# A dense MLP split in two places: first layer at the end of its own sequence, second layer inside the next sequence's attention loop

### What is the reference?

```python
xn = _layernorm(x)                                  # input of both branches
# branch 1, for each of the 4 sequences
y = _layernorm(xn) * ln1_g + ln1_b
attn = windowed_attention(y @ W_qkv) @ W_O + b_O    # 16 heads, windows of 32
u, g = split(y @ W_ug + b_ug); g = sigmoid(g)
states = scan(A, y @ B_w + u)                       # along the tokens
x2 = xn + g * attn + (1 - g) * (states @ C_w)
h = _layernorm(x2) * ln2_g + ln2_b
out1 = x2 + gelu(h @ mlp_W1 + mlp_b1) @ mlp_W2 + mlp_b2     # 128 -> 512 -> 128
# branch 2, all 2048 tokens
out2 = layernorm(top2_weighted(expert_mlp_e(xn)))   # 8 experts, 128 -> 512 -> 128
return x + out1 + out2
```

### What does the change do?

For sequences 0 and 1 the first MLP layer with its GELUs comes right behind place 9 of their own sequence (banks GA, GB, GC, GB), and the second layer is issued in four chunks inside the attention loop of the following sequence, after the scores of steps 1, 2, 8 and 9, into bank EO, which the expert tiles use outside the loop. Its result is added to the accumulator by VectorE right after the loop. Sequence 2 keeps both layers in sequence 3, as sequence 3 keeps its own. `PLAN` moves one expert step of sequences 0 and 1 from place 11 to place 7. The projections at the start of `attend` wait for the GELUs that read the banks, and the places where bank OV and EO come free are moved.

```diff
--- before.py
+++ after.py
@@ -69,10 +69,11 @@
 RING = 6
 STEPS = 12
 AHEAD = 2
-PLAN = ((0, 0, 0, 0, 3, 2, 2, 1, 1, 1, 1, 1),
-        (1, 1, 1, 1, 1, 1, 1, 1, 1, 1, 1, 1),
+PLAN = ((0, 0, 0, 0, 3, 2, 2, 2, 1, 1, 1, 0),
+        (1, 1, 1, 1, 1, 1, 1, 2, 1, 1, 1, 0),
         (1, 1, 1, 1, 1, 1, 1, 1, 1, 1, 0, 1),
         (1, 2, 2, 1, 0, 0, 0, 0, 0, 0, 0, 0))
+MLP2_AT = (1, 2, 8, 9)
 HALF = T * P
 ROWS = K * HALF + 1
 MAGIC = 0x5F3759DF
...
@@ -354,6 +356,9 @@
 
             for b in range(NB):
                 attend(b, lambda n: beside(b, n))
+
+        def eo_before(b, n):
+            return min(NT, sum(map(sum, PLAN[:b])) + sum(PLAN[b][:n]) - AHEAD)
 
         def he_before(b, n):
 
@@ -640,7 +645,7 @@
                 warm(ACT.Gelu, 2 * b + 1)
                 for n in range(4, 6):
                     beside(n)
-                if b:
+                if b == NB - 1:
                     mlp(b - 1, [GA, GB, GA, GB])
                 for n in range(6, 9):
                     beside(n)
@@ -648,8 +653,8 @@
                 act.activation(hT[:, :], GC[:, :], ACT.Identity, scale=vec[:, V_G2:V_G2 + 1],
                                bias=vec[:, V_B2:V_B2 + 1]).then_inc(act_hT, 1)
                 beside(9)
-                if b == NB - 1:
-                    mlp(b, [GA, GB, GC, GA])
+                if b != NB - 2:
+                    mlp(b, [GA, GB, GC, GB])
                 for n in range(10, STEPS):
                     beside(n)
 
@@ -793,9 +798,10 @@
 
             def attend(b, beside):
                 pe.wait_ge(xa_ready, b + 1)
-                need(pe, act_gelu, FC * (b - 1))
+                need(pe, act_gelu, min(FC * (b - 1) + 1, FC * (NB - 2)))
                 need(pe, act_hT, b)
                 mm(GA[:, :], wqkv[:, 0:D], xa[:, :], start=True, stop=True).then_inc(pe_q, 1)
+                need(pe, act_gelu, min(FC * b, FC * (NB - 2)))
                 mm(GB[:, :], wqkv[:, D:2 * D], xa[:, :], start=True, stop=True).then_inc(pe_k, 1)
                 if b:
                     beside(0)
@@ -831,6 +837,10 @@
                                           qT[:, j * W:(j + 1) * W], kx[:, m, :, j * W:(j + 2) * W],
                                           start=True, stop=True)
                         last.then_inc(pe_scores, 1)
+                    if 0 < b < NB - 1 and c in MLP2_AT:
+                        if c == MLP2_AT[0]:
+                            need(pe, dve_eo, eo_before(b, 4))
+                        mlp2(b - 1, MLP2_AT.index(c), EO)
                     if c == 3:
                         pe.wait_ge(dve_scan, b + 2)
                         pe.wait_ge(act_vx, 1)
@@ -839,7 +849,6 @@
                             last = mm(GA[:, t * P:(t + 1) * P], states[:, t * P:(t + 1) * P], cw[:, :],
                                       start=True, stop=True)
                         last.then_inc(pe_y, 1)
-                        need(pe, dve_acc, b - 1)
                     if c >= 3:
                         n = c - 3
                         if n == NCH - 2:
@@ -856,6 +865,7 @@
                 last = pv(NBLK - 1, False)
                 last.then_inc(pe_pv, 1)
                 pe.wait_ge(dve_sub, NCH * b + NCH + 2)
+                need(pe, dve_acc, min(b, NB - 2))
                 beside(4)
                 pe.wait_ge(dve_rden, 2 * b + 1)
                 bias_row(GC[:, :], R_O)
@@ -864,46 +874,46 @@
                     last = per_tile(GC, oT, wo[:, :], h)
                 last.then_inc(pe_attn, 1)
                 beside(5)
-                if b:
-                    mlp1(b - 1, [GA, GB, GA, GB])
+                if b == NB - 1:
+                    mlp1(b - 1, [GA, GB, GA, GB], b)
                 for n in range(6, 8):
                     beside(n)
-                if b:
-                    pe.wait_ge(dve_oT, 2 * b + 2)
-                    mlp2(b - 1)
+                if b == NB - 1:
+                    for c in range(FC):
+                        mlp2(b - 1, c, OV)
                 beside(8)
                 pe.wait_ge(dve_h, b + 1)
                 for t in range(TB):
                     last = nc.tensor.transpose(GC[:, t * P:(t + 1) * P], hh[:, t * P:(t + 1) * P], ident)
                 last.then_inc(pe_hT, 1)
                 beside(9)
-                if b == NB - 1:
-                    mlp1(b, [GA, GB, GC, GA])
+                if b != NB - 2:
+                    mlp1(b, [GA, GB, GC, GB], b)
                 beside(10)
                 if b == NB - 1:
                     pe.wait_ge(dve_acc, b)
-                    mlp2(b)
+                    for c in range(FC):
+                        mlp2(b, c, OV)
                 beside(11)
 
-            def mlp1(b, banks):
+            def mlp1(b, banks, at):
                 pe.wait_ge(act_hT, b + 1)
+                pe.wait_ge(act_y, at + 2)
+                pe.wait_ge(dve_rden, 2 * at + 2)
                 for c in range(FC):
-                    if c == 0:
-                        pe.wait_ge(act_y, min(b + 3, NB + 1))
-                    if c == 1 and b + 1 < NB:
-                        pe.wait_ge(dve_rden, 2 * b + 4)
                     if banks[c] in banks[:c]:
                         pe.wait_ge(act_gelu, FC * b + banks.index(banks[c]) + 1)
                     mm(banks[c][:, :], m1[:, c * P:(c + 1) * P], hT[:, :], start=True, stop=True).then_inc(pe_mlp1, 1)
 
-            def mlp2(b):
-                bias_row(OV[:, :], R_M2)
-                for c in range(FC):
-                    pe.wait_ge(act_gelu, FC * b + c + 1)
-                    for t in range(TB):
-                        last = mm(OV[:, t * P:(t + 1) * P], gT[:, c, t * P:(t + 1) * P], m2[:, c, :],
-                                  start=False, stop=(c == FC - 1), skip_group_check=True)
-                last.then_inc(pe_mlp2, 1)
+            def mlp2(b, c, out):
+                if c == 0:
+                    bias_row(out[:, :], R_M2)
+                pe.wait_ge(act_gelu, FC * b + c + 1)
+                for t in range(TB):
+                    last = mm(out[:, t * P:(t + 1) * P], gT[:, c, t * P:(t + 1) * P], m2[:, c, :],
+                              start=False, stop=(c == FC - 1), skip_group_check=True)
+                if c == FC - 1:
+                    last.then_inc(pe_mlp2, 1)
 
 
             def rows_T(t):
@@ -1158,6 +1168,8 @@
                         v.wait_ge(act_exp, NCH * b + i + 1)
                         v.transpose(pS[:, 2 * i:2 * i + 2, :, :].rearrange("p a g q -> p (a g q)"),
                                     pr[:, i % 2, :]).then_inc(dve_pT, 1)
+                if 0 < b < NB - 1:
+                    sum_up(b - 1)
                 for h in range(2):
                     q = slice(h * SEQ // 2, (h + 1) * SEQ // 2)
                     v.wait_ge(pe_den, 2 * b + h + 1)
@@ -1216,7 +1228,7 @@
                 v.wait_ge(xh_out[b], 16 * K)
                 if b == 0:
                     v.wait_ge(xh_gap, 16)
-                tt(acc[:, bass.ds(b * TB, TB), :], tok3(OV[:, :]), tok3(mix[:, 0, :]), ALU.add
+                tt(acc[:, bass.ds(b * TB, TB), :], tok3((EO if b < NB - 2 else OV)[:, :]), tok3(mix[:, 0, :]), ALU.add
                    ).then_inc(dve_acc, 1)
 
             def finish(t):
```

More of the change, by code:

```diff
@@ L299, in program @@
         act_exp, act_y, act_hT, act_gelu = sem("act_exp"), sem("act_y"), sem("act_hT"), sem("act_gelu")
-        dve_kx, dve_vT, dve_vx, dve_scan, dve_max = sem("dve_vT"), sem("dve_kx"), sem("dve_vx"), sem("dve_scan"), sem("dve_max")
+        dve_kx, dve_vT, dve_vx = sem("dve_kx"), sem("dve_vT"), sem("dve_vx")
+        dve_scan, dve_max = sem("dve_scan"), sem("dve_max")
         dve_sub, dve_pT, dve_rden, dve_oT = sem("dve_sub"), sem("dve_pT"), sem("dve_rden"), sem("dve_oT")
```

### What does the profiler show before the change?

The page is one execution under the profiler, slowest core; times in us unless marked ns, Lnnn a source line. Parts: engine busy times, 40 slices in busy tenths (PEclk is TensorE's granted clock), DMA queues, the critical chain, the costliest instruction groups (busy, mean ns, idle before and its releaser), DMA issues.

```text
span 259.3 us, 6027 instructions
## 1 busy us (share of the span) xinstructions
PE 197.1 (76%) x2151; PEld 147.9 (57%) x2151; DVE 177.3 (68%) x519; ACT 150.7 (58%) x370; POOL 140.8 (54%) x141
## 2 busy tenths in 40 slices
PE   0078118966999997768999996969999995859850
PEld 0044003525999784438699694537897872435550
DVE  3858999993563189795623279997321569999995
ACT  1087992257577796243738695245747881286450
POOL 1140004687787778886646767896642344871220
PEclk9999755995899999997999999999999999999995
DMA  6764003931489978100756878004568102900005
GB/s 195 219 192 133 0 0 103 345 130 40 138 225 335 341 217 276 63 3 13 215 165 190 266 214 276 16 3 122 144 195 266 61 31 65 273 2 3 1 0 162
DMA packets 23023, 36.55 MB, mean 141 GB/s; under 512 B 2833, under 2 KB 16498, under 8 KB 22994
## 3 DMA queue, kind: packets, MB, share of 16 engines
q1 hardware_dynamic: 20498, 31.06, 38.3%
q0 software_dynamic: 2496, 5.12, 7.1%
HBM read 30.46 MB, written 5.70 MB: 139 GB/s over the span
## 4 chain that ended last, share of the span: by engine, by line
PE 46%; DVE 37%; issue 6%; POOL 5%; ACT 2%; DMA 2%; SPq 0%; DVEq 0%
PE S L921 13%; PE EO L932 12%; DVE smax L1148 4%; DVE sc L1153 4%; DVE S L1146 3%; DVE pS L1159 3%; PE OV L904 3%; PE S L830 2%; PE XT L913 2%; POOL pT L472 2%; DVE pT L1067 2%; DMA x<-in_x 2%; PE GA L897 1%; POOL expert_rows L515 1%; PE GB L897 1%
## 5 line engine op out<-in xcount | busy, mean ns | idle before, releaser
L515 POOL DMA_INDIRECT expert_rows<-eo,oid x39 | 43.7, 1120 | 31.2 <-DVE eo L1226 25.4
L508 POOL DMA_INDIRECT xg<-token_rows,gid x39 | 39.7, 1018 | 37.0 <-DVE gid L1078 22.6
L678 ACT ACTIVATE heT<-S,pk 128x128 f32<-128x128 f32 x156 | 44.6, 374 | 10.3 <-PE S L921 9.8
L1226 DVE TENSOR_TENSOR eo<-EO,pk 128x128 f32<-128x128 f32 x39 | 11.3, 290 | 53.9 <-PE EO L932 49.3
L472 POOL TENSOR_TENSOR pT<-pS,const 128x512 f32<-128x512 f32 x32 | 40.6, 1277 | 11.5 <-DVE pS L1159 11.4
L921 PE MATMUL S<-xeT,pk 128*128 128x128 f32 x312 | 44.1, 287 | 0.0
L932 PE MATMUL EO<-pk,heT 128*128 128x128 f32 x312 | 42.3, 279 | 0.7 <-DVE eo L1226 0.7
L921 PEld LDWEIGHTS S<-xeT,pk 128*128 128x128 f32 x312 | 40.5, 203 | 1.6 <-issue 1.4
L830 PE MATMUL S<-kx,qT 128*32 128x256 f32 x512 | 35.2, 404 | 6.6 <-DVE sc L1153 4.9
L932 PEld LDWEIGHTS EO<-pk,heT 128*128 128x128 f32 x312 | 38.9, 196 | 1.1 <-ACT heT L678 0.6
L634 ACT ACTIVATE pr<-sc 128x256 f32<-128x256 f32 x32 | 13.4, 418 | 44.2 <-DVE sc L1153 44.2
(11 more groups left out here) (196 smaller groups left out, 319.8 us busy)
## 6 DMA issues: line engine op xcount, KB each, us to landing
pk<-in_pk SPq DMA_DIRECT2D x39, 579.0 KB, 5.1
token_rows<-xhat SPq DMA_DIRECT2D x8, 256.0 KB, 3.6
pk<-expert_rows SPq DMA_DIRECT2D x8, 256.0 KB, 4.8
x<-in_x SPq DMA_DIRECT2D x4, 256.0 KB, 4.3
xg<-token_rows,gid POOLq DMA_INDIRECT x39, 4.3
expert_rows<-eo,oid POOLq DMA_INDIRECT x39, 4.5
m<-in_m SPq DMA_DIRECT2D x2, 256.0 KB, 3.2
out<-comb SPq DMA_DIRECT2D x1, 512.0 KB, 3.0
```

The lines of the kernel that those rows point to most:

```text
L508: pool.indirect_dma_start(xg[:, u, :], None, xh_d, bass.IndirectOffsetOnAxis(ap=gid[:, t:t + 1], axis=0)).then_inc(row_in[u], 16)
L515: pool.indirect_dma_start(es_d, bass.IndirectOffsetOnAxis(ap=oid[:, t:t + 1], axis=0), eo[:, u, :], None).then_inc(row_out[u], 16)
L678: ins = act.activation(heT[:, u, c * P:(c + 1) * P], S[u][:, c * P:(c + 1) * P], ACT.Gelu, bias=pk[:, b1 + c:b1 + c + 1])
```

### How fast was the old version?

| | |
|---|---|
| median of 3 runs (lowest to highest) | 260.27 us (259.69 to 262.28) |
| profiled execution: its time, its span | 261.16 us, 259.3 us |
| TensorE matmul busy | 197.1 us (76%) |
| VectorE busy | 177.3 us (68%) |
| ScalarE busy | 150.7 us (58%) |
| GpSimd busy | 140.8 us (54%) |
| chain that ended last | TensorE 46%, VectorE 37%, issue 6%, GpSimd 5% |

### What was expected?

TensorE was taken to bound the stretches between attention phases and VectorE the phases; +2.1 + 0.5 - 3.7 + 0.8 - 7.3 + 0.5 = -7.1 us gave 253.2 us, between 250.6 and 256.4.

### Faster or slower?

Faster: a run takes 1.4% less time than it did.

| | before | after |
|---|---|---|
| median of 4 runs (lowest to highest) | 261.27 us (259.69 to 262.39) | 256.73 us (256.30 to 259.26) |
| ratio after to before | | 0.986, 95% interval 0.982 to 0.991 |
| profiled execution: its time, its span | 261.16 us, 259.3 us | 256.36 us, 254.5 us |
| TensorE busy | 197.1 us (76%) | 198.3 us (78%) |
| chain that ended last | TensorE 46%, VectorE 37% | TensorE 43%, VectorE 39% |

The kernel became faster by 1.4% (0.9 to 1.8%, that is 2.4 to 4.8 us).

The account below looks back on a forecast made before the run.

Parts of the forecast that it names:

- the direction: Stretches between attention phases: TensorE is busy nearly throughout, so its work moved from there into the attention phases shortens the time.
- The step that failed: Attention loops of sequences 1 and 2: a second MLP layer of 3.7 us costs only 0.5 and 0.8 us there.
- the chunks that overrun VectorE's pace: Attention loop: a chunk of 0.9 us beside scores of 0.9 us slightly exceeds VectorE's 1.6 us pace.
- VectorE's sum of 0.7 us: Attention phases: adding the second layer's result to the accumulator joins VectorE's work, 0.7 us.
- the first stretch grow by 3.7 us: Ahead of the first phase: one first layer moves in from the second stretch, +3.7 us, partly free.
- the first phase shrink by 1.1 us: Attention phase of sequence 1: 1.6 us of GpSimd lag goes, 0.5 us is paid for the second layer.
- 1.6 us of waiting for GpSimd's late gathers and scatters: First phase: GpSimd's late first mask product makes it 1.6 us longer than the second; TensorE arriving 3.7 us later removes this.
- 0.5 us of new waiting: Third stretch: without MLP work the second layer norm has less cover, some 0.5 us of wait.
- the second shrank by 0.9 us less than forecast: Second stretch, behind the first phase: forecast to lose 3.7 us of TensorE work.
- the third by 0.3 us less: Third stretch: forecast change -6.8 us, from 7.3 us of work removed and 0.5 us of wait added.
- The strongest way to the other side: Loop waits out whole chunks, 3.7 us a phase; key projection waits some 2 us for GELUs; near 262.5 us; slower: 0.04.

### Why was the prediction wrong: the direction held, the price of the moved work was set too low?

(A phase is the time from the first scores of an attention loop to the attention projection behind it, a stretch the time from there to the next first scores. The first, second and third phase are those of sequences 1, 2 and 3; the first stretch lies ahead of the first phase.)

*What gained.* The forecast was 253.2 us, between 250.6 and 256.4; 256.73 us was measured. It said that TensorE time taken out of the stretches between the attention phases comes off the end, since TensorE is busy there nearly throughout. This held. With the second layer put back behind the loop, and the first layer left in its new place, the kernel took 261.24 us, level with the kernel before (ratio 1.001, 0.997 to 1.006); with the second layer inside the loop it took 256.73 us (ratio 0.986, 0.982 to 0.991). The main cause of the measured gain is therefore the new place of the second layer of sequences 0 and 1, which leaves two stretches 3.58 and 3.44 us shorter and costs two attention phases 1.7 to 1.8 us each. By these figures it is worth about 3.5 us, an estimate; the rest of the difference goes with a fall of the clock that took 1.6 us in the kernel with the layer put back and about 0.8 us in the changed one (see the end, below). Moving the first layer by itself gained nothing that can be measured.

*The step that failed: what a second layer costs inside the loop.* The forecast took 0.8 us in the second phase and 0.5 us in the first, since VectorE sets the pace there and TensorE is idle for some 4 us of such a phase; most of the 3.7 us of a second layer was to vanish in these gaps. An undisturbed phase is 19.18 to 19.26 us long without these matmuls and 20.95 us with them, so each costs 1.7 to 1.8 us; with the matmuls left out altogether the kernel took 254.08 us. In the second phase this is 1.0 us of the 2.3 us by which the gain between the two profiles falls short of the forecast; the rest is waiting in the stretches and the clock (below). The forecast named both things that cost, the chunks that overrun VectorE's pace "a little" and VectorE's sum of 0.7 us, but its 0.8 us is hardly more than the sum alone turned out to cost:

- The sum: behind the loop VectorE adds the second layer's result, 0.69 us, but ahead of two reciprocals of 1.7 us each, and only after a wait of 1.1 us for TensorE's last chunk. The normalised output came 2.82 us later after the first scores, and only 1.06 us of slack were there. With the sum put between the reciprocals both phases fell by 0.73 us and the kernel took 254.61 us.
- The chunks: at the loop's start, chunks of about 1 us between scores of 1 us left VectorE waiting 0.31 and 0.50 us for scores. Behind the second of these waits VectorE is 0.99 us later than in the kernel before, and 1.02 us at its last transposes, so the loop loses its 1.0 us there. This is read from the traces, and it is the whole of the 1.0 us per phase that stayed with the sum moved; no run put the chunks elsewhere.

*The first stretch and the first phase.* The forecast let the first stretch grow by 3.7 us, for the first layer that comes into it, and the first phase shrink by 1.1 us: 1.6 us of waiting for GpSimd's late gathers and scatters would go, and 0.5 us be paid for the second layer. 3.74 and -1.04 us were measured, but that the phase came out as forecast is luck. It paid 1.8 us and not 0.5, and it won more than 1.6 us. In the kernel before it was 2.8 us above the 19.19 us of the second phase; the wait for the mask product was 1.24 us of it, and most of the rest was TensorE at half clock behind the loop, where one expert step took 1.91 and 1.40 us instead of 1.06 each. In the changed kernel neither is there:

```profile
107.30 0.32 PE L790 MATMUL OV<-pT,vx 128*32 128x64 f32 x8 [1.24 <-POOL pT L472]
...
118.61 1.91 PE L921 MATMUL S<-xeT,pk 128*128 128x128 f32 x8
120.31 1.40 PE L932 MATMUL EO<-pk,heT 128*128 128x128 f32 x8
```

(timeline of TensorE in the kernel before). With the first layer alone moved, the first phase was 19.18 us, without a wait for the first mask product, and GpSimd was busy in it for 15.37 us with 13 operations instead of 17.25 us with 15: with 3.7 us more ahead of the phase GpSimd does catch up. The 3.74 us should not be read too finely either: front and first stretch together grew by 3.01 us here, and by 2.1 to 3.4 us in the four other kernels with the same code up to there.

*The stretches.* The forecast took 0.5 us of new waiting, in the third stretch only; the second shrank by 0.9 us less than forecast and the third by 0.3 us less. With only the first layer moved the second stretch grew by 0.78 us, although it gave up one first layer and received another. What is missing in the second stretch lies in the three expert steps that now come right behind the first one after the projection: by their starts they took 6.56 us (126.63 to 133.19), where three usual steps of 1.90 us take 5.70. At the longest of them TensorE waits for VectorE's addition of an expert tile, which stands in program order behind the second layer norm's moments; the kernel before, with a first MLP layer in that place, has no such wait there:

```profile
130.16 1.13 PE L942 MATMUL EO<-pk,heT 128*128 128x128 f32 x8 [0.33 <-DVE eo L1238]
```

(timeline of TensorE in the changed kernel). By this reading the MLP had covered that time. Moving one such addition forward brought 257.77 us and no gain, as the wait passed to the next.

*The end.* The third phase and what follows took 47.39 us instead of 46.61 us. The code there differs by one bank and the places of a few waits, and that is not the reason: with the second layer put back, and the same code at the end, it took 46.62 us. In the profiled execution the clock was at half speed (0.51 in the trace) from 227 to 229 us, where the projection took 1.91 us instead of 1.16 (changed kernel, then kernel before):

```profile
226.82 1.91 PE L785 MATMUL GC<-wo,oT 128*128 128x128 f32 x8 [0.72 <-DVE oT L1181]
...
232.39 1.16 PE L780 MATMUL GC<-wo,oT 128*128 128x128 f32 x8 [0.73 <-DVE oT L1169]
```

The forecast had nothing for the clock. In each of the six kernels traced it fell to half at the end of just one of the three phases, or right behind it: of the first in the kernel before, at about 1.5 us, and of the third in the changed kernel, at about 0.8 us. So some 0.8 us of the 4.8 us between the two profiles goes with the place of that fall.

*The strongest way to the other side* was that every chunk is waited out, 3.7 us a phase, and the key projection is held by the GELUs; neither was seen: the phases paid 1.7 to 1.8 us, and the key projection followed the query projection without a wait in both sequences.

### What carries over to other kernels?

Idle time of an engine inside a loop is not room for as much work: look at where the gaps lie and what the next operation of each other engine waits for, above all at the loop's end, where a short addition placed ahead of a long operation delays all behind it. When matmuls are taken out of a stretch, ask which wait they had covered. Compare two phases of the same trace only after looking at their clock, or a slow one is put down to the wrong engine.

### What did the runs show of the hardware?

- A float32 reciprocal of 128x256 from PSUM took 1.69 to 1.75 us on VectorE, four times the 0.42 us of the reduce and the subtraction of the same shape in the loop. The Trainium skill, VectorE: DVE Perf Modes, section "First, the fixed hardware budget", says that the reciprocal runs as an iterative divide. The rows show that it is dear and not how it is computed.
- The granted clock fell from the upper of its two levels, 2.4 GHz, to the lower, 1.2 GHz, at another place from kernel to kernel. In the three kernels without second-layer matmuls in the loop (the kernel before, the layer put back, the layer left out) one of the first two phases ended at half speed, with a mean of 0.92 over the phase, after a loop in which TensorE was busy for 15 of 19 us; the other of the two, with the same loop, read 1.00. In the three kernels with them, at 19 of 20 to 21 us, both phases read 1.00, but the clock fell for a while behind the third phase, and what follows its first scores took 47.03 to 47.39 us instead of 46.61 to 46.62 us. These are one trace of each kernel, so the link is seen, not proved. The Trainium skill, TensorE: Matmul & The Clock Gate, section "What's actually happening", says that the clock follows how busy TensorE has recently been. The rows agree in part: both phases kept full speed where their loops were busier, but of two equal phases of one kernel one fell and the other did not, and no run here tells why the third phase then falls.
